# A transformer block: the first group of the first sequence stacked by TensorE with 0/1 products, and a reordered turn

## What was changed

`EARLY = 1`: for the first sequence, group 0 of `qkT` is no longer filled by DMAs. TensorE multiplies `qk_parts` by matrices of zeros and ones (`place`, made at the start on GpSimd and ScalarE), so that each row comes out in its place in PSUM, and ScalarE and VectorE copy the result to `qkT`. All other stacking, r = 0 too, goes to SyncE's queue, and GpSimd issues no DMAs any more. The turn is reordered: `down(p - 2, MU - 2)` runs ahead of `scores(p, 1)`, `ln_transpose(1, p)` ahead of `down(m, 2)`, and in the first two turns the qkv products, transposes, normalisations and modulation rows have other places.

```diff
             def stack(n):
                 sp.wait_ge(s_qkl, BLOCKS * n + BLOCKS)
-                for k in range(BLOCKS):
+                for k in range(1 if n < EARLY else 0, BLOCKS):
                     sp.wait_ge(s_score, scored_before(n, k))
                     stack_rows(sp, s_stk[k], k, 2, Q_HI, K_LO)
                     stack_rows(sp, s_stk[k], k, 1, Q_LO, K_HI)
-                    if n >= STACK_SPLIT:
-                        stack_rows(sp, s_stk[k], k, 0, Q_HI, K_HI)
+                    stack_rows(sp, s_stk[k], k, 0, Q_HI, K_HI)
...
-            def stack_high(n):
-                pool.wait_ge(s_qkh, BLOCKS * n + BLOCKS)
-                for k in range(BLOCKS):
-                    pool.wait_ge(s_score, scored_before(n, k))
-                    stack_rows(pool, s_stkh[k], k, 0, Q_HI, K_HI)
...
+            def place_rows(n):
+                if n == 0:
+                    pe.wait_ge(s_place, 1)
+                pe.wait_ge(s_qkl, BLOCKS * n + BLOCKS)
+                for c, parts in enumerate(((Q_HI, Q_LO), (K_HI, K_LO))):
+                    two = placed_bank(n, c)
+                    for at, width in ((0, 512), (512, BLOCKS * SEQ - 512)):
+                        for i, part in enumerate(parts):
+                            last = nc.tensor.matmul(psum[0:PLACED, two + at // 512, 0:width], place[:, 2 * c + i, :],
+                                                    qk_parts[:, part, :, :].rearrange("p b n -> p (b n)")[:, at:at + width],
+                                                    start=(i == 0), stop=(i == 1))
+                    last.then_inc(s_placed, 1)
...
+            def read_placed_q(n):
+                act.wait_ge(s_placed, 2 * n + 1)
+                act.wait_ge(s_score, BLOCKS * n)
+                at = 512 * placed_bank(n, 0)
+                nc.scalar.activation(qkT[0:PLACED, 0, 0, :, :].rearrange("p b n -> p (b n)"), flat[0:PLACED, at:at + BLOCKS * SEQ],
+                                     ACT.Copy).then_inc(s_placed_q, 1)
...
                 scores(p, 0)
                 if older:
+                    down(p - 2, MU - 2)
                     pe.wait_ge(s_xs[1], p)
                 scores(p, 1)
                 if older:
-                    down(p - 2, MU - 2)
                     down(p - 2, MU - 1)
                 scores(p, 2)
+                if p == 0:
+                    pe.wait_ge(s_v, 4)
+                    ln_transpose(0, 2)
+                    pe.wait_ge(s_exp, 2)
+                    for kind in range(4, 6):
+                        last = mod_rows_product(kind, 2 * kind - 3)
+                    last.then_inc(s_rowmm, 1)
                 values(p, 0)
...
                     up(m, 4)
-                    down(m, 2)
                     pe.wait_ge(s_pg, TILES * p + 2)
                     ln_transpose(1, p)
+                    down(m, 2)
```

More of the change, by code:

```diff
@@ L29 @@
 SROWS = SHIFT + 1
+PLACED = HALF + SHIFT
 VW = 32
@@ L46 @@
 HBUFS = 3
-STACK_SPLIT = 8
+EARLY = 1
 O_BANK, QK_BANK = 6, 2
@@ L79, in dit_block @@
         hid_lo = sb("hid_lo", [P, HBUFS, 2 * SEQ], F32R)
-        with nc.sbuf_tensor("mod_rows", [SEQS, ROWS, H], F32) as mod_rows:
+        with nc.sbuf_tensor("mod_rows", [SEQS, ROWS + 1, H], F32) as mod_rows:
             pass
@@ L101, in dit_block @@
         gate2 = sb("gate2", [P, H])
+        with nc.sbuf_tensor("col_mean", [P, 3, 2 * NH], F32) as col_mean:
+            pass
         gated_b2 = sb("gated_b2", [P, H])
@@ L113, in dit_block @@
         silu = sb("silu", [KM + 1, 3, SEQS])
-        b2_rows = sb("b2_rows", [SEQS, H])
-        col_mean = sb("col_mean", [P, 3, 2 * NH])
+        place = sb("place", [BROWS, 4, PLACED], F32R)
         g_both = sb("g_both", [P, 2, HD])
@@ L143, in xs, with stacked, placed_bank @@
             return xs_early if which == 0 and n == 1 else xs_own[which]
[L145 to L149, removed]
+        def stacked(n, k):
+            return 96 * (n + 1) if k else 96 * max(n + 1 - EARLY, 0)
+        def placed_bank(n, c):
+            return 2 if c == 0 else 4 if n == 0 else 0
         def score_bank(p, u):
@@ L154, in qkv_bank @@
         def qkv_bank(n, t):
-            return 0 if n < 2 and t == 1 else 6
+            return 6 if t == 0 or n > 2 else 4 if n == 2 else 0
         def ln_bank(which, n):
-            return 6 if which else 0 if n == 2 else 2
+            return 6 if which else {2: 0, 3: 4}.get(n, 2)
         def qk_bank(n, i):
@@ L196, in dit_block @@
         s_stk = [sem(f"qk_low_stacked_{k}") for k in range(BLOCKS)]
-        s_stkh = [sem(f"qk_high_stacked_{k}") for k in range(BLOCKS)]
+        s_place0, s_place, s_placed = sem("placement_zeroed"), sem("placement_set"), sem("first_rows_placed")
+        s_placed_q, s_placed_k = sem("placed_q_read"), sem("placed_k_read")
         s_score, s_exp = sem("scores_done"), sem("exp_done")
@@ L289, in _ @@
             load_mod(slice(2 * H, NMOD), s_mod2)
-            sp.dma_start(b2_rows[:, :], b2.broadcast_to((SEQS, H))).then_inc(s_b2, 16)
+            sp.dma_start(mod_rows[:, ROWS, :], b2.broadcast_to((SEQS, H))).then_inc(s_b2, 16)
             load_weights("proj")
@@ L323, in _ @@
                 if p == 0:
+                    sp.wait_ge(s_rowmm, 3)
+                    sp.dma_start(raw_w2[:, :, :], w2.rearrange("(k p) n -> p k n", p=P)).then_inc(s_w2raw, 16)
+                    sp.wait_ge(s_rows, 6)
+                    sp.wait_ge(s_gb2, 1)
+                    sp.dma_start(mod_scratch[:, :, :], mod_rows[:, 0:ROWS, :]).then_inc(s_stored, 16)
+                    sp.wait_ge(s_stored, 16)
+                    load_scale(0, 3)
+                    load_residual(0)
+                    load_scale(1, 0)
+                    load_gate2(0)
+                    load_gated_b2(0)
                     stack(p + 1)
@@ L357, in ln_power @@
                                         ALU.pow).then_inc(s_rstd[which], 1)
+            pool.wait_ge(s_qkz, 1)
+            nc.gpsimd.memset(place[:, :, :].bitcast(F32), 0.0).then_inc(s_place0, 1)
             pool.wait_ge(s_const, 1)
-            pool.wait_ge(s_qkz, 1)
-            def stack_high(n):
-                pool.wait_ge(s_qkh, BLOCKS * n + BLOCKS)
-                for k in range(BLOCKS):
-                    pool.wait_ge(s_score, scored_before(n, k))
-                    stack_rows(pool, s_stkh[k], k, 0, Q_HI, K_HI)
+            pool.wait_ge(s_place0, 1)
             ln_power(0, 0)
             ln_power(0, 1)
-            stack_high(0)
             ln_power(0, 2)
             for p in range(SEQS):
[L372 to L376, removed]
+                if p + 3 < SEQS:
                     ln_power(0, p + 3)
@@ L439, in qk_transpose @@
                 last.then_inc(s_qkT, 1)
-            def scores(p, u):
-                if u % BLOCKS == 0:
-                    pe.wait_ge(s_stk[u // BLOCKS], stacked(p))
-                    pe.wait_ge(s_stkh[u // BLOCKS], stacked_high(p))
+            def place_rows(n):
[10 more added lines that the diff above has]
+                    last.then_inc(s_placed, 1)
+            def scores(p, u):
+                if u == 0 and p < EARLY:
+                    pe.wait_ge(s_placed_q, p + 1)
+                    pe.wait_ge(s_placed_k, 2 * p + 2)
+                elif u % BLOCKS == 0:
+                    pe.wait_ge(s_stk[u // BLOCKS], stacked(p, u // BLOCKS))
                 if u >= 2 and (u != 3 or p == 1):
@@ L528, in _ @@
             last.then_inc(s_bcmm, 1)
[L529 to L532, removed]
             pe.wait_ge(s_w["qkv"], 2)
@@ L544, in _ @@
             pe.wait_ge(s_v, 1)
+            pe.wait_ge(s_mod2, 32)
+            for kind in range(2, 4):
+                last = mod_rows_product(kind, 4 + kind)
+            last.then_inc(s_rowmm, 1)
+            pe.wait_ge(s_rows, 4)
             for half in range(2):
                 qkv(1, 0, half)
+            pe.wait_ge(s_v, 2)
+            qkv(1, 1, 0)
             qk_transpose(0, 0)
@@ L550, in _ @@
             qk_transpose(0, 2)
[L551 to L559, removed]
+            qkv(1, 1, 1)
+            place_rows(0)
             pe.wait_ge(s_flag, 1)
@@ L566, in _ @@
                 if p == 0:
-                    pe.wait_ge(s_qkl, BLOCKS)
-                    pe.wait_ge(s_rows, 6)
+                    pe.wait_ge(s_v, 3)
                 elif p + 2 < SEQS:
@@ L578, in _ @@
                         pe.wait_ge(s_pg, TILES)
+                    if p < EARLY:
+                        pe.wait_ge(s_placed_q, p + 1)
+                        pe.wait_ge(s_placed_k, 2 * p + 2)
                     for k in range(BLOCKS):
-                        pe.wait_ge(s_stk[k], stacked(p))
-                        pe.wait_ge(s_stkh[k], stacked_high(p))
+                        pe.wait_ge(s_stk[k], stacked(p, k))
                     for n in range(TILES * GROUPS):
@@ L612, in _ @@
                 scores(p, 3)
-                if p == 1:
-                    pe.wait_ge(s_pg, TILES)
-                    ln_transpose(1, 0)
                 scores(p, 4)
```

(153 more changed lines are left out.)

21 lines of the change are left out of this document (removed).

## The program it belongs to

```python
mod = jax.nn.swish(c) @ w_mod + b_mod
sh_msa, sc_msa, g_msa, sh_mlp, sc_mlp, g_mlp = jnp.split(mod, 6, axis=1)
xn = _ln(x) * (1 + sc_msa[:, None, :]) + sh_msa[:, None, :]
qkv = (xn @ w_qkv + b_qkv).reshape(B, N, 3, NH, HD).transpose(2, 0, 3, 1, 4)
q, k, v = (qkv[0], qkv[1], qkv[2])
q = _ln(q, g_q)
k = _ln(k, g_k)
attn = jax.nn.softmax(jnp.einsum('bhqd,bhkd->bhqk', q, k) * HD ** (-0.5), axis=-1)
o = jnp.einsum('bhqk,bhkd->bhqd', attn, v)
o = o.transpose(0, 2, 1, 3).reshape(B, N, H) @ w_proj + b_proj
x = x + g_msa[:, None, :] * o
xn2 = _ln(x) * (1 + sc_mlp[:, None, :]) + sh_mlp[:, None, :]
h = jax.nn.gelu(xn2 @ w1 + b1, approximate=True)
x = x + g_mlp[:, None, :] * (h @ w2 + b2)
```

## Baseline

| what | before |
|---|---|
| median of three runs | 360.61 us |
| profiled execution, its time and its span | 360.35 us, 358.6 us |
| mean granted TensorE clock | 0.942 of full speed |
| TensorE busy (products) | 312.6 us, 87% |
| VectorE busy | 228.3 us, 64% |
| ScalarE busy | 208.8 us, 58% |
| GpSimd busy | 39.3 us, 11% |

### Profiler output for the unedited kernel

The page is one execution under the profiler, slowest core; times in us unless marked ns, Lnnn a source line. Parts: engine busy times, 40 slices in busy tenths (PEclk is TensorE's granted clock), DMA queues, the critical chain, the costliest instruction groups (busy, mean ns, idle before and its releaser), DMA issues.

```text
span 358.6 us, 6496 instructions
## 1 busy us (share of the span) xinstructions
PE 312.6 (87%) x2400; PEld 258.6 (72%) x2400; DVE 228.3 (64%) x553; ACT 208.8 (58%) x350; POOL 39.3 (11%) x78
## 2 busy tenths in 40 slices
PE   2997839944989899998999899989998899879995
PEld 1465616643669786996699768977797589659995
DVE  3678680868857758764868387748474777335632
ACT  6088346634676558655874586567647673764340
POOL 3010400040003000300030002200030021000000
PEclk9999887966899989998999899989999999999999
DMA  7970158446314431445125410550046125510020
GB/s 215 244 232 3 46 150 259 139 117 170 106 33 114 146 114 38 117 140 139 42 63 150 146 41 18 146 172 17 35 128 167 47 57 148 160 45 2 1 51 33
DMA packets 22059, 37.54 MB, mean 105 GB/s; under 512 B 4016, under 2 KB 14746, under 8 KB 22024
## 3 DMA queue, kind: packets, MB, share of 16 engines
q1 hardware_dynamic: 19720, 31.77, 30.9%
q0 software_dynamic: 2304, 5.31, 5.6%
HBM read 18.72 MB, written 2.42 MB: 59 GB/s over the span
## 4 chain that ended last, share of the span: by engine, by line
PE 76%; DVE 7%; ACT 5%; issue 5%; DMA 3%; SPq 1%; POOL 1%; DVEq 0%; ACTq 0%
PE psum L404 31%; PE psum L510 18%; PE psum L463 9%; PE psum L451 6%; PE psum L437 4%; PE psum L385 3%; PE psum L412 2%; PE psum L474 2%; ACT prob L748 2%; DMA qkT<-qk_parts 2%; DMA raw_mod<-in_b_mod 1%; SPq L224 1%; PE psum L414 1%; POOL qkT L224 1%; ACT xs_tail_mlp L708 1%
## 5 line engine op out<-in xcount | busy, mean ns | idle before, releaser
L748 ACT ACTIVATE prob<-psum 128x1024 f32<-128x1024 f32 x64 | 63.1, 1020 | 36.4 <-PE psum L451 35.6
L451 PE MATMUL psum<-qkT 55*128 55x256 f32 x256 | 30.3, 339 | 22.0 <-DVE xs_tail_mlp L933 8.9
L764 ACT ACTIVATE hidden<-psum 128x512 f32<-128x512 f32 (+1 forms) x40 | 21.9, 548 | 45.0 <-PE psum L404 45.0
L510 PE MATMUL psum<-w_hi,hid_hi 128*128 128x288 f32 x144 | 46.8, 325 | 0.0
L451 PEld LDWEIGHTS psum<-qkT 55*128 55x128 f32 x256 | 20.0, 203 | 36.6 <-issue 16.3
L510 PE MATMUL psum<-w_hi,hid_lo 128*128 128x288 f32 x144 | 46.1, 320 | 0.0
L510 PE MATMUL psum<-w_lo,hid_hi 128*128 128x288 f32 x144 | 45.9, 319 | 0.0
L1023 DVE TENSOR_TENSOR hid_lo<-hidden,hid_hi 128x512 fp32r<-128x512 f32 (+1 forms) x40 | 25.5, 637 | 23.4 <-ACT hid_hi L764 23.4
L224 POOL DMA_DIRECT2D qkT<-qk_parts x48 | 24.1, 510 | 123.8 <-ACT qk_parts L742 123.8
L463 PE MATMUL psum<-prob,v_ext 128*32 128x256 f32 x512 | 36.0, 401 | 1.4 <-ACT prob L748 1.0
L510 PEld LDWEIGHTS psum<-w_hi,hid_hi 128*128 128x128 f32 x144 | 30.7, 213 | 0.8
(11 more groups left out here) (151 smaller groups left out, 663.8 us busy)
## 6 DMA issues: line engine op xcount, KB each, us to landing
qkT<-qk_parts SPq DMA_DIRECT2D x96, 108.0 KB
qkT<-qk_parts POOLq DMA_DIRECT2D x48, 108.0 KB, 3.9
x_ln<-in_x SPq DMA_DIRECT2D x8, 288.0 KB, 4.9
scale_rows_mlp<-mod_scratch SPq DMA_DIRECT2D x8, 288.0 KB, 4.3
gate<-mod_scratch SPq DMA_DIRECT2D x16, 144.0 KB, 3.5
x_res<-in_x SPq DMA_DIRECT2D x8, 288.0 KB, 4.1
out<-y SPq DMA_DIRECT2D x8, 288.0 KB, 2.2
scale_rows_qkv<-mod_scratch SPq DMA_DIRECT2D x5, 288.0 KB, 3.7
```

Of the source, the lines that this page charges most:

```text
L451: last = nc.tensor.matmul(psum[:, two + j, kt * SEQ:(kt + 1) * SEQ], qkT[rows, u // BLOCKS, 1, u % BLOCKS, kt * P:(kt + 1) * P], qkT[rows, ...
L510: last = nc.tensor.matmul(psum[:, t, 0:H], a[:, i % HBUFS, tok], w[:, f, :], start=(f == 0 and n == 0), stop=(f == FT - 1 and n == 2))
L748: nc.scalar.activation(prob[:, u % 4, :].rearrange("p (c n) -> p c n", c=2), psum[:, score_bank(p, u):score_bank(p, u) + 2, :], ACT.Exp).t ...
L764: last = nc.scalar.activation(dst[:, i % HBUFS, 0:n], psum[:, 4 + i % 2, 0:n], ACT.Gelu_apprx_tanh)
```

## On the chip

Faster: a run takes 6.6% less time than it did.

| | before | after |
|---|---|---|
| median | 360.45 us (359.35 to 365.12, 4 runs) | 337.37 us (334.87 to 338.45, 4 runs) |
| ratio, 95% interval | 1 | 0.9342 (0.9273 to 0.9411) |
| span of the profiled execution | 358.6 us | 335.6 us |
| mean granted clock | 0.942 | 0.959 |

A forecast was written before the change was run, and what follows sets the result against it. The prediction took TensorE, busy 87% of the span, to bound the kernel. From 360.6 us it took 5 for the start and 19 for later turns and added 3 for SyncE's stacking: 340 us, range 332 to 351.

The forecast's parts named there:

- 6 x 3.2 = 19 us: Six later turns: TensorE's 1.5 us wait before the second scores and 1.7 us of granted clock should go, gaining 19 us.
- clock term: Six later turns: 18 products after the wait take 4.11 us instead of 2.4, so idle time costs a second 1.7 us.
- The start: First sequence: first scores begin near 45 instead of 52.00 us, 7 us earlier; net gain 5 us.
- work moved into the first turn: First sequence's turn: products of the last two modulation rows (3.08 us) and a transpose take back about 2 us.
- the step that gave all of it to placing: Start: 0/1 products (estimated 1.5 us) and two copies of about 0.9 us replace twelve DMAs, first scores 7 us earlier.
- Stacking on SyncE alone: Each turn: 18 DMAs on SyncE take about 19.4 us, the third group lands near when its scores are wanted; 3 us lost.
- The wait that was to stay: Behind the first turn: TensorE's wait of 3.8 us stays.
- the largest term: Six later turns: earlier transpose and twelve down products ahead of the second scores remove wait and clock loss, gaining 19 us.

## Review

### Why the prediction was right, and which of its terms were off

The forecast was 340 us in a range of 332 to 351; measured were 337.37 us.

**The main cause: the transpose of the MLP input now stands ahead of the last down products, which takes TensorE's wait in each of six later turns away.** It was forecast as 6 x 3.2 = 19 us: a wait of 1.5 us and 1.7 us lost to the clock behind it. With both moves of the turn put back, the kernel took 351.59 us instead of 337.37, and the six waits of 1.5 us were back. From the third turn on the changed kernel gained 16.0 us, and with both moves put back 14.4 of them were lost again; the rest is about one fall of the clock (1.5 us): behind these waits it fell four times with the moves put back and five times in the kernel before. So the other changes to the later turns have no measurable share of their own. The step was right in kind and its clock term was too large, in two ways. Where the clock had fallen, 18 products took 4.11 us and at full clock 2.58, so a fall costs 1.5 us. And the clock fell behind five of the six waits in the kernel before, not behind all. That makes 8.9 us of waits and 5 x 1.53 = 7.7 us of clock, 16.6 us in all, beside the measured 16.0. In the changed kernel TensorE is busy for 34.60 of the 34.60 us of such a turn, at granted clock 1.00:

```profile
116.50:151.10 34.60, 34.60 (x294) 29.51 (x293) 26.37 (x66) 24.31 (x42) 1.77 (x2) 1.00 0.41 112
```

(The columns are the window and its length, the busy time of TensorE, its weight loads, VectorE, ScalarE and GpSimd, the granted clock, the DMA share and GB/s.)

One thing stands behind this that the forecast did not name. VectorE's normalised MLP input, which the transpose reads, is ready at 159.6 us in the kernel before and at 148.1 in the changed one, 1.4 and 3.0 us ahead of the first scores of the turn:

```profile
158.70 0.94 DVE L923 SCALAR_TENSOR_TENSOR z_mlp<-z_mlp,ln_rstd_mlp,scale_rows_mlp 128x288 f32<-128x288 f32 x2
```

```profile
147.13 0.95 DVE L964 SCALAR_TENSOR_TENSOR z_mlp<-z_mlp,ln_rstd_mlp,scale_rows_mlp 128x288 f32<-128x288 f32 x2
```

In the kernel before, the twelve products that the transpose has to pass start at 158.7, so an earlier transpose would have waited about 1 us there, by estimate from these rows. That it found its input ready is the work of VectorE's new order, in which both passes over the input run without the split of a hidden block between them. Every changed kernel here kept it, and what the earlier transpose is worth without it was not measured.

**Two moves where one was enough.** The forecast named both the earlier transpose and the twelve down products put ahead of the second scores. With the earlier transpose alone the kernel took 334.93 us, and no wait was left. With the moved down products alone it took 342.60 us: ScalarE, which has to copy the transposed input ahead of its exponentials, began them 1.6 us later after the first scores, and TensorE waited for them instead. The two moves are not two halves of one gain: the earlier transpose carries all of it, the moved down products alone about two thirds (0.025 of 0.037 in the ratio), and added to the transpose they cost 0.2 us in each turn (34.57 against 34.37).

**The start.** The forecast said that placing by TensorE would bring the first scores from 52 to near 45 us, that work moved into the first turn would take back 2 us, and that 5 us would stay. The scores started at 44.22, the products took 1.62 us against 1.5 estimated and a copy on ScalarE 0.81 against 0.9, 0.7 us were given back in the first turn, and 7.0 us stayed. But the step that gave all of it to placing holds only against DMAs on two queues, as the kernel before has them. With the first sequence stacked by DMAs and all else changed, its scores started at 49.06 us and the kernel took 341.98 us: against SyncE alone, placing is worth 4.8 us at that place and about 4 us in all. With GpSimd's queue in use too, the kernel took 345.67 us without placing and 339.06 with it, 6.6 us. The other 2.9 us at that place are time of the DMAs and not of TensorE's new order, as the low parts are ready no earlier: counted from SyncE's first issue the first group took 11.0 us in the kernel before, 9.7 in the changed one with both queues and 8.1 with one. Stacking on one queue thus brings 1.6 us of it, and why the DMAs took 1.3 us more in the kernel before stays open. That 7.0 us stayed instead of 5 is also in part chance: kernels with the same start differ by up to 2.3 us at the third sequence.

**Stacking on SyncE alone.** The forecast counted a loss of 3 us, scaling 12 issues in 12.95 us to 18 in 19.4. That step failed: 18 took 14.8 us and TensorE never waited for them. The twelve had been slow because GpSimd's six ran beside them. With those put back on GpSimd, twelve issues took 13.23 us again, and the kernel 339.06 us, the same within the measurement; its profile shows a new wait of 5.71 us for a DMA ahead of the second sequence's scores, which start 1.9 us later. The Trainium skill, page "DMA: Bandwidth & Descriptors", section "Issuing engines are not separate DMA queues", says that transfers issued by several engines run on the same 16 DMA engines and interleave, and that only the time of the issuing sequencer is saved. The trace agrees, and here even of that little was left: 14.8 us for eighteen on one queue against 13.23 us for twelve and six on two.

**The wait that was to stay.** The wait behind the first turn for the low part of the fourth sequence's input was forecast to stay at 3.8 us; it is 4.9 us. TensorE arrives 8.2 us earlier and the chain of VectorE that it waits for ends 7.1 us earlier.

The sum came within 3 us in part by luck, because the errors had opposite signs: 3 us too much for the later turns, 2 us too little for the start, and 3 us of loss that never came. The mechanism of the largest term was right.

### What to carry to other kernels

Price a short wait of TensorE by the wait and by what the granted clock takes behind it, but read from each place whether the clock fell there. Ask first whether the producer can be issued earlier and only then whether other work can fill the wait: filling hides the wait of one engine, while the engine in between stays late. Don't scale the time of a row of DMA issues by their count when another queue's transfers ran beside it.

### What the runs showed of the hardware that had not been expected

- Behind a wait of 1.5 us the granted clock fell from 2.4 to 1.2 GHz in nine of the twelve cases read from the kernel before and from the one with both moves of the later turns put back, and 18 products took 4.11 us instead of 2.58. Behind the third sequence's wait it fell in the first of these kernels and not in the second; behind the last sequence's it fell in neither. Ahead of each wait TensorE had run six short transposes and the four products of the first scores.
- The same instructions, between 48 and 54 us, ran at granted clock 0.61 in one kernel and 1.00 in another whose program differs only later; eleven of the products there took 5.13 us and 2.84 us. By the scores of the third sequence the two kernels were 2.3 us apart, 1.0 of it from before this stretch. That is as much as the effects of less than 1% that one would like to read from a single profile.
- DMAs of a second queue slow the issuing of the first: SyncE's third issue of a group took between 1.38 and 2.78 us with GpSimd's six DMAs beside it (at the start with and without the new order, and in the second turn with the first group placed), and 0.78 us alone.
